# A fused attention and mixture-of-experts layer: the beginning rearranged, and the residual add taken from VectorE to TensorE and ScalarE

## The diff under test

The loads of x are split in five groups instead of four, and the weights are ordered by their first use, with semaphores of their own. VectorE normalises sequences 0 and 1 and GpSimd sequences 2 and 3, into a buffer of their own, by (x - mean) * rstd; ScalarE normalises only sequences 4 to 7. The shift for those is one instruction of VectorE for each group in place of one on ScalarE for each tile. Statistics of the first sequence come right behind the copy that makes `spread`; those of groups 2, 3 and 4 move into the steps. Five matmuls of warming become four at the start, and four more follow the first transpose. TensorE projects q ahead of k and v for sequences 2 to 7. ScalarE copies the transposed x ahead of the decays. The residual is a matmul of x with the identity, which accumulates in PSUM with the projection by Wo, and ScalarE copies the sum to `x1`.

```diff
@@ -14,11 +14,12 @@
 ST = CAP // P
 FT = F // P
 PAIRS = HD // 2
-GROUPS = ((0, TT), (TT, 2 * TT), (2 * TT, 4 * TT), (4 * TT, SEQS * TT))
+GROUPS = ((0, TT), (TT, 2 * TT), (2 * TT, 4 * TT), (4 * TT, 6 * TT), (6 * TT, SEQS * TT))
+EARLY = 4
 ROW = C + 2
 DROP = 8192.0
 OUT_ROWS = N + CAP
-WARM_START, WARM = 5, 18
+WARM_START, WARM = 4, 18
...
                 a, z = GROUPS[i]
                 sp.dma_start(xall[:, a:z, :], x_tiles[:, a:z, :]).then_inc(S[f"x_in{i}"], 16)
             load_x(0)
+            sp.dma_start(wk_s[:, :], wk).then_inc(S["w_kv"], 16)
+            sp.dma_start(wv_s[:, :], wv).then_inc(S["w_kv"], 16)
             load_x(1)
-            for dst, src in ((wk_s, wk), (wq_s, wq), (wg_s, wg), (wv_s, wv), (wgt_s, wgt), (wo_s, wo)):
-                sp.dma_start(dst[:, :], src).then_inc(S["weights"], 16)
-            sp.dma_start(router_rows[:, :], w_g).then_inc(S["w_router"], 16)
+            sp.dma_start(wgt_s[:, :], wgt).then_inc(S["w_gates"], 16)
+            sp.dma_start(wq_s[:, :], wq).then_inc(S["w_q"], 16)
+            sp.dma_start(wg_s[:, :], wg).then_inc(S["w_gates"], 16)
             load_x(2)
             load_x(3)
+            sp.dma_start(router_rows[:, :], w_g).then_inc(S["w_router"], 16)
+            sp.dma_start(wo_s[:, :], wo).then_inc(S["w_o"], 16)
+            load_x(4)
             for b in range(2):
                 sp.dma_start(w1[:, b, :], fc_rows[b * C:(b + 1) * C, :]).then_inc(w1_in[b], 16)
...
@@ -308,6 +314,12 @@
                            allow_small_or_imprecise_dtypes=True).then_inc(S["consts"], 1)
 
 
+            def norm_early(q):
+                pool.wait_ge(S["ln1_rs"], 6)
+                for n in range(q * TT, (q + 1) * TT):
+                    nc.gpsimd.tensor_scalar(xn_early[:, n, :], xall[:, n, :], ln1_mv[:, n, 0:1], ln1_rstd[:, n:n + 1],
+                                            ALU.subtract, ALU.mult).then_inc(S["xn23_ready"], 1)
+
             def read_out(q, b, j):
 
...
@@ -353,8 +365,12 @@
                 if within(s - 2, SEQS):
                     dispatch(s - 2, b, 0, 1)
                     dispatch(s - 2, b, 1, 1)
+                if s == -1:
+                    norm_early(2)
                 if within(s + 1, SEQS):
                     read_out(s + 1, o, 0)
+                if s == 0:
+                    norm_early(3)
                 if within(s, SEQS - 1):
                     norm_gate(s, b)
...
@@ -393,19 +409,15 @@
             def first_norms(i):
 
                 part = slice(*GROUPS[i])
-                act.wait_ge(S["ln1_ready"], i + 1)
+                act.wait_ge(S["ln1_mv"], GROUPS[i][1])
                 nc.scalar.activation(ln1_log[:, part], ln1_mv[:, part, 1], ACT.Ln, bias=eps_ln[:, 0:1]).then_inc(S["ln1_rs"], 1)
                 act.wait_ge(S["ln1_rs"], 2 * i + 1)
                 nc.scalar.activation(ln1_rstd[:, part], ln1_log[:, part], ACT.Exp, scale=-0.5).then_inc(S["ln1_rs"], 1)
-                act.wait_ge(S["ln1_rs"], 2 * i + 2)
-                for n in range(*GROUPS[i]):
-                    nc.scalar.activation(ln1_shift[:, n:n + 1], ln1_negmean[:, n:n + 1], ACT.Identity,
-                                         scale=ln1_rstd[:, n:n + 1]).then_inc(S["ln1_shift"], 1)
 
             def norm_x(q):
 
-                act.wait_ge(S["ln1_shift"], (q + 1) * TT)
-                if since(q, 1):
+                act.wait_ge(S["ln1_shift"], 1 if q * TT < GROUPS[3][1] else 2)
+                if since(q, EARLY + 1):
                     act.wait_ge(S["xT_ps"], q)
                 for t in range(TT):
...
@@ -505,6 +517,10 @@
                 nc.scalar.activation(r_o[:, :], den_log[:, :], ACT.Exp, scale=-0.5).then_inc(S["r_o"], 1)
 
 
+            def keep_x1(q, b):
...
                     exp_gap(s - 2)
                 if within(s + 1, SEQS):
                     gate_abs(s + 1)
-                if within(s + 2, SEQS):
+                if within(s + 2, SEQS) and s + 2 >= EARLY:
                     norm_x(s + 2)
                 if within(s + 1, SEQS):
                     gate_exp(s + 1)
+                if within(s - 1, SEQS):
+                    keep_x1(s - 1, o)
+                if within(s + 1, SEQS):
                     log_means(s + 1)
                     gate_log(s + 1)
                 if within(s - 1, SEQS):
                     log_var(s - 1)
                     norm_x1(s - 1)
-                if within(s + 1, SEQS):
+                if s == -1:
+                    first_norms(2)
+                    norm_kv(0)
+                if within(s, 2):
+                    first_norms(s + 3)
+                if within(s + 2, SEQS):
+                    copy_xn(s + 2, b)
+                if s == -2:
+                    first_norms(1)
+                if s == -1:
+                    decays(0, 0)
+                    sigmoid(0)
+                if within(s, SEQS - 1):
                     norm_kv(s + 1)
                     sigmoid(s + 1)
                     decays(s + 1, o)
-                if within(s + 2, SEQS):
-                    copy_xn(s + 2, b)
                 if s == SEQS - 1:
                     square_o(s, b)
...
@@ -576,8 +605,6 @@
                 if within(s + 2, SEQS):
                     square_q(s + 2, b)
                     copy_q(s + 2, b)
-                if s < 1:
-                    first_norms(s + 3)
             steps(step, SEQS)
 
...
@@ -669,27 +696,37 @@
                 for n in tiles:
                     dve.wait_ge(S["ln1_st"], n + 1)
                     nc.vector.bn_aggr(ln1_mv[:, n, :], ln1_st[:, n, :]).then_inc(S["ln1_mv"], 1)
-                part = slice(*GROUPS[i])
-                dve.wait_ge(S["ln1_mv"], GROUPS[i][1])
-                nc.vector.tensor_scalar(ln1_negmean[:, part], ln1_mv[:, part, 0], -1.0, None, ALU.mult).then_inc(S["ln1_ready"], 1)
-
-            first_stats(0)
-            first_stats(1)
-
-            dve.wait_ge(S["weights"], 6 * 16)
-            nc.vector.tensor_copy(wgt_x[:, :, :], wgt_s[:, :].unsqueeze(2).broadcast_to([P, HEADS, HD])).then_inc(S["setup"], 1)
-
-            dve.wait_ge(S["ident_ready"], 2)
-            nc.vector.tensor_copy(spread[:, :, :, :], ident[:, :].rearrange("p (h e) -> p e h", e=HD).unsqueeze(3)
-                                  .broadcast_to([P, HD, HEADS, HD])).then_inc(S["setup"], 1)
-            first_stats(2)
-            first_stats(3)
+
             def late_setup():
 
                 dve.wait_ge(S["consts"], 4)
                 for e in range(HD):
                     nc.vector.tensor_scalar(pick[:, e, :, e], mean_head[:, :].rearrange("p (h e) -> p h e", e=HD)[:, :, e],
                                             float(HD), None, ALU.mult).then_inc(S["setup"], 1)
+
+            def norm_early(q):
+                dve.wait_ge(S["ln1_rs"], 2 * q + 2)
+                for n in range(q * TT, (q + 1) * TT):
+                    nc.vector.tensor_scalar(xn_early[:, n, :], xall[:, n, :], ln1_mv[:, n, 0:1], ln1_rstd[:, n:n + 1],
+                                            ALU.subtract, ALU.mult).then_inc(S["xn01_ready"], 1)
+
+            def first_shift(i):
+                part = slice(*GROUPS[i])
+                dve.wait_ge(S["ln1_rs"], 2 * i + 2)
+                nc.vector.scalar_tensor_tensor(out=ln1_shift[:, part], in0=ln1_mv[:, part, 0], scalar=-1.0, in1=ln1_rstd[:, part],
+                                               op0=ALU.mult, op1=ALU.mult).then_inc(S["ln1_shift"], 1)
+
+            dve.wait_ge(S["ident_ready"], 2)
+            nc.vector.tensor_copy(spread[:, :, :, :], ident[:, :].rearrange("p (h e) -> p e h", e=HD).unsqueeze(3)
+                                  .broadcast_to([P, HD, HEADS, HD])).then_inc(S["setup"], 1)
+            first_stats(0)
+            norm_early(0)
+            first_stats(1)
+            late_setup()
+            norm_early(1)
+
+            dve.wait_ge(S["w_gates"], 2 * 16)
+            nc.vector.tensor_copy(wgt_x[:, :, :], wgt_s[:, :].unsqueeze(2).broadcast_to([P, HEADS, HD])).then_inc(S["setup"], 1)
 
             def log_sigmoid(q):
...
@@ -771,11 +808,6 @@
                 if since(q, 1):
                     dve.wait_ge(S["x1_ps"], q)
                 nc.vector.tensor_tensor(yT[:, :], OT[b][:, 0:T], r_silu[:, :], ALU.mult).then_inc(S["y_ready"], 1)
-
-            def residual(q, b):
-                dve.wait_ge(S["x1_ps"], q + 1)
-                nc.vector.tensor_tensor(x1[:, bass.ds(q * TT, TT), :], OT[b][:, 0:T].rearrange("p (t c) -> p t c", t=TT),
-                                        xall[:, bass.ds(q * TT, TT), :], ALU.add).then_inc(S["x1_ready"], 1)
 
             def second_stats(q):
...
@@ -857,13 +889,14 @@
                 nc.vector.tensor_tensor(slot[:, q, :, :], slot_f[:, :, :], off[:, :, :], ALU.add).then_inc(S["slot_ready"], 1)
 
             def step(s, b, o):
-                if s == -1:
-                    late_setup()
                 if s == 0:
                     dve.wait_ge(S["router_ps"], 1)
```

(66 more changed lines are left out.)

## The program it belongs to

```python
def attn(x, Wq, Wk, Wv, Wg, Wgt, Wo):        # x is (8, 256, 128)
    q, k, v = rmsnorm(x @ Wq), rmsnorm(x @ Wk), rmsnorm(x @ Wv)
    g = x @ Wg
    gt = log_sigmoid(x @ Wgt) / 16           # one decay for each head and row
    # for each head: S_t = exp(gt_t) * S_(t-1) + k_t^T v_t ; o_t = q_t S_t * scale
    o = chunk_gate_retention(q, k, v, gt, 32)
    return (silu(g) * rmsnorm(o)) @ Wo       # rmsnorm of o over each head
def ffn(x, w_g, c_fc, c_proj):
    logits = x @ w_g.T
    top_logits, top_idx = top_k(logits, 2)   # softmax of the two is their weight
    # rows go to expert slots in order, up to 640 for each expert
    h = square(relu(buf @ c_fc))             # 128 -> 512
    # h @ c_proj (512 -> 128), times the weight, summed over the two experts
x = x + attn(layernorm(x), ...)
x = x + ffn(layernorm(x), ...)
```

## Where the time went without the edit

| | us |
|---|---|
| median of three runs | 227.15 (227.07 to 229.18) |
| the profiled execution, its own time | 227.67 |
| the profiled execution, span of the trace | 225.9 |

### Its profile

How to read it: one execution, slowest core, us unless ns; L and a number is a source line. 1 busy time by engine, 2 the same in 40 slices (tenths; PEclk the granted TensorE clock), 3 DMA queues, 4 the chain that set the end, 5 groups by cost and what they waited for, 6 DMA issues and landing times.

```text
span 225.9 us, 3827 instructions
## 1 busy us (share of the span) xinstructions
PE 183.9 (81%) x1167; PEld 160.8 (71%) x1167; DVE 170.5 (75%) x510; ACT 120.0 (53%) x306; POOL 111.4 (49%) x121
## 2 busy tenths in 40 slices
PE   7739897997979798896964796998999899999300
PEld 5438685886858586784842685998999899999300
DVE  4688898999999999998966503765866857776843
ACT  4667587949679594945355203825426336244100
POOL 8004261526839394875736750053744736547700
PEclk9997999999999999997697589999999999999955
DMA  4899993000000000000001114333625616139667
GB/s 105 237 276 203 290 403 138 0 0 26 13 25 25 15 24 25 24 26 24 12 13 49 50 47 118 105 91 109 186 55 155 178 36 195 36 111 320 207 221 222
DMA packets 27700, 24.82 MB, mean 110 GB/s; under 512 B 2560, under 2 KB 22032, under 8 KB 27680
## 3 DMA queue, kind: packets, MB, share of 16 engines
q1 hardware_dynamic: 24032, 19.30, 30.5%
q0 software_dynamic: 2304, 4.24, 5.7%
q10 hardware_dynamic: 1344, 1.05, 1.4%
HBM read 12.44 MB, written 12.66 MB: 111 GB/s over the span
## 4 chain that ended last, share of the span: by engine, by line
PE 32%; DVE 31%; DMA 11%; ACT 10%; issue 9%; POOL 2%; POOLq 1%; DVEq 0%; SPq 0%; ACTq 0%
PE bank L1276 12%; DVE state L750 10%; PE wide L1247 9%; DMA xe<-slots 6%; DVE wide L737 5%; PE bank L1088 3%; PE bank L1234 2%; DVE qs L758 2%; POOL slots L339 2%; DVE zg_ls L700 2%; DMA own_in<-own 2%; PE bank L1089 2%; DVE v_lo L715 1%; DVE ln_st L783 1%; DVE log_sum L722 1%
## 5 line engine op out<-in xcount | busy, mean ns | idle before, releaser
L375 POOL DMA_INDIRECT pairs<-y,tags x30 | 29.3, 977 | 36.8 <-DVE y L986 31.6
L339 POOL DMA_INDIRECT slots<-rows,slot x32 | 31.8, 992 | 30.3 <-DVE slot L857 19.0
L318 POOL TENSOR_TENSOR qs<-state,qT 128x512 f32<-128x512 f32 x24 | 30.8, 1284 | 29.1 <-DVE state L750 28.3
L750 DVE TENSOR_TENSOR_SCAN state<-decay,wide 128x512 f32<-128x512 f32 x32 | 38.6, 1207 | 0.1
L1276 PE MATMUL bank<-w,h 128*128 128x128 f32 x320 | 37.3, 275 | 0.2 <-DVE h L961 0.2
L1276 PEld LDWEIGHTS bank<-w,h 128*128 128x128 f32 x320 | 36.7, 192 | 0.4 <-DVE h L961 0.4
L1129 PE MATMUL wide<-qs,pick 128*128 128x256 f32 x128 | 32.8, 388 | 0.4 <-DVE qs L758 0.4
L1129 PEld LDWEIGHTS wide<-qs,pick 128*128 128x128 f32 x128 | 24.0, 194 | 6.7 <-issue 3.1
L589 ACT CAST x_hi<-bank 128x384 fp32r<-128x384 f32 (+1 forms) x16 | 6.7, 423 | 36.3 <-PE bank L1234 36.3
L954 DVE TENSOR_TENSOR h<-h_relu 128x640 f32<-128x640 f32 x28 | 23.1, 823 | 3.3 <-ACT h_relu L602 2.9
L1114 PE MATMUL wide<-v_hi,spread 128*128 128x256 f32 x64 | 22.8, 377 | 2.8 <-DVE v_lo L715 2.5
(11 more groups left out here) (151 smaller groups left out, 413.7 us busy)
## 6 DMA issues: line engine op xcount, KB each, us to landing
slots<-empty_rows SPq DMA_DIRECT2D x8, 325.0 KB, 9.0
xe<-slots SPq DMA_DIRECT2D x8, 325.0 KB, 3.3
w<-L_ffn_c_fc SPq DMA_DIRECT2D x8, 256.0 KB, 3.9
w<-L_ffn_c_proj SPq DMA_DIRECT2D x8, 256.0 KB, 3.7
pair_in<-pairs SPq DMA_DIRECT2D x4, 512.0 KB, 5.9
pairs<-zero_rows SPq DMA_DIRECT2D x6, 320.0 KB, 6.8
own<-zero_rows SPq DMA_DIRECT2D x6, 320.0 KB, 7.6
own_in<-own SPq DMA_DIRECT2D x6, 256.0 KB, 3.7
```

Of the source, the lines that this page charges most:

```text
L318: nc.gpsimd.tensor_tensor(qs[:, j % 2, :].rearrange("p (e t) -> p e t", e=2), state[:, j % 2, :].rearrange("p (e t) -> p e t", e=2), qT[:, ...
L339: nc.gpsimd.indirect_dma_start(out=slots, out_offset=bass.IndirectOffsetOnAxis(ap=slot[:, q, t, c:c + 1].bitcast(u32), axis=0), in_=rows[: ...
L375: nc.gpsimd.indirect_dma_start(out=table, out_offset=bass.IndirectOffsetOnAxis(ap=tags[:, b, j, 1:2].bitcast(u32), axis=0), in_=y[:, b, j, ...
L750: nc.vector.tensor_tensor_scan(state[:, j % 2, :], decay[:, b, :], VE[j % 2], 0.0, ALU.mult, ALU.add).then_inc(S["scan_done"], 1)
```

## A guess before measuring

VectorE was taken to bound the attention steps. Residual 1.9 us plus beginning 2.7 us, less 0.3 us in the tail, summed to 4.3 us, so 227.15 becomes 222.9 us, range 220.6 to 225.6 us.

## Measured

The kernel now needs 2.7% less time.

The changed kernel took 223.07 us (median of four executions, 220.75 to 225.58); the kernel before, in the same comparison, 227.94 us. The ratio is 0.9734 with a 95% interval of 0.9673 to 0.9796: faster by 2.0 to 3.3%. The profiled execution took 223.97 us, with a span of 222.0 us against 225.9.

A forecast was written before the change was run, and what follows sets the result against it.

The forecast's parts named there:

- a residual taken off the engine that sets the pace: Attention steps: seven of eight residual adds leave VectorE's stream, 0.27 us a step, 1.9 us in all.
- 0.3 us lost in the tail: Last sequence: the added TensorE matmuls lie in its serial tail, minus 0.3 us.
- a shorter beginning: Start of the kernel: shorter ScalarE chain, earlier weights, moved statistics and earlier xnT copy, less GpSimd and statistics costs: 2.7 us.
- the bound of the steps: Attention steps, 56 to 72 us: VectorE sets the pace, busy 15.71 of 16.00 us; TensorE 14.34, ScalarE 12.87.
- the price of the add: VectorE's steps: the add takes 0.41 us, the next scan starts 0.34 us after it began; seven adds at most 2.4 us.
- a fuller TensorE: Attention steps: two added matmuls take TensorE from 90% to about 95% of a shorter step, so 0.27 us a step counted.
- ScalarE's copy of the transposed x: Beginning: xnT copied ahead of the decays, with K and V weights arriving alone and late statistics half moved, about 1 us.
- The first part: Ahead of the first transpose: ScalarE's shifts and normalisations, 0.49 + 0.89 us, become at most 0.41 us on VectorE: 1.0 us saved.
- those of the second 1.1: Beginning: the second sequence's 0.77 us and shifts of about 0.3 us leave ScalarE's chain, 1.1 us.
- weights, statistics and copy order 1.0: Beginning: K and V weights arriving alone, half the late statistics moved out, xnT copied ahead of the decays: about 1 us.
- where the prediction had 0.4: Beginning: GpSimd's fourth-sequence normalisation ahead of its gate product, and four statistics tiles in a full VectorE step, give 0.4 us back.
- The experts only started earlier: Expert stage, behind the attention steps: it only starts earlier, with no gain of its own in the sum.

## Review

### Why the prediction came out right in time, and where its steps missed

The prediction said 222.9 us (220.6 to 225.6), from a residual taken off the engine that sets the pace (1.9 us over the steps, 0.3 us lost in the tail) and a shorter beginning (2.7 us). Measured were 223.07 us against 227.94, ratio 0.9734. The direction and the bound of the steps (VectorE) were right. The terms were not: the residual and the tail were taken too favourably and a gain in every step was left out, so that the sum came within 0.2 us is partly luck. The gain forecast was 4.3 us; the medians differ by 4.9 us and the spans of the profiled executions by 3.9.

**The main cause is the new beginning with its new order, not the residual.** With the add put back on VectorE and all else of the change kept, the kernel took 223.64 us, ratio 0.9763. With the residual alone moved it took 226.89 us against 228.26, ratio 0.9942. The product of the two ratios, 0.971, fits the 0.9734 of the whole. In the traces the changed kernel is 2.34 us ahead when it starts to scan the third sequence, gains 2.16 us more over the next five steps (of about 0.41 us a step, 0.23 come with ScalarE's earlier copy of the transposed x and 0.18 with the residual), and is 4.50 us ahead at VectorE's last computation of slots.

**The residual was oversized: 0.18 us a step, not 0.27.** The prediction took the price of the add from the next scan's start, 0.34 us after the add's own, and took 0.07 us off it for a fuller TensorE. Moving it took a step from 12.90 to 12.72 us in the kernel before, and from 12.67 to 12.49 in the changed one. The price itself was too high. The scan reads what the product ahead of the add writes; with the add between them it started 0.94 us behind that product, without it 0.73 us. An independent instruction starts 0.60 us behind the same product (72.02 to 72.62 us), so a dependent one waits 0.13 us more, and the add had filled that: 0.34 less 0.13 is the 0.21 us measured here; the step as a whole shows 0.18. The Trainium skill says in "VectorE: DVE Perf Modes", section "The DRAIN you can't avoid", that the next operation waits until the pipe is empty, and that one which is not held back starts earlier. The traces agree: the independent one starts 0.09 us ahead of the 0.69-us product's recorded end, the dependent one 0.03 to 0.04 us behind it.

**A gain of 0.23 us a step was missing.** The prediction named ScalarE's copy of the transposed x, now ahead of the decays, but counted it in the beginning only. In the kernel before, that copy came behind four exponentials; k and v were then projected late, the square of k and v ended at 67.76 us, and the subtraction on VectorE that waits for it (`v_lo`), due at about 67.6, started at 67.85. With this one order changed in the kernel before, the step went from 12.90 to 12.67 us. VectorE showed 98% busy, and the wait still lay in the remaining 2%, once in every step.

**The beginning gained more and gave back more than the 2.7 us.** Up to the first scan the prediction's three parts (shifts and normalisations of the first sequence 1.0, those of the second 1.1, weights, statistics and copy order 1.0) add up to 3.1 us, and the first scan came 2.98 us earlier (16.42 to 13.44 us). The first part held: the first transposes came 0.94 us earlier, though VectorE's two normalisations took 0.60 us and not 0.41. How the other 2.04 us divide was not tried. At the second sequence the lead was 4.25 us, and most of the added 1.27 us is the clock: before, TensorE idled 2.54 us up to 13.40 us and 1.31 us up to 16.14 us, its granted clock then fell from 1.00 to 0.50, and the projections of k and v took 2.08 us (16.14 to 18.22) instead of 1.12. With matmuls of warming in those gaps of the kernel before, the clock stayed at 1.00 and the second sequence began 0.94 us earlier; the time fell to 227.19 us, ratio 0.9959. The Trainium skill describes in "TensorE: Matmul & The Clock Gate", Part 1, two clocks, 1.2 and 2.4 GHz, the choice between them made by TensorE's recent activity; these traces agree, with 0.50 after the gaps and 1.00 once they are filled.

Then 1.91 us of the lead were lost up to the third sequence, where the prediction had 0.4. The trace has two parts: VectorE waited 0.92 us for the gate product, which stood behind GpSimd's normalisation of the fourth sequence (1.57 us), and four tiles of statistics took 1.05 us of VectorE's time ahead of a scan (29.02 to 30.07 us). With the normalisation moved ahead, into GpSimd's idle time, the third sequence began 1.01 us earlier. The part of the statistics was not tried by itself. The net at the third sequence is 2.34 us, where 2.7 was forecast.

**The tail behind the last scan took back 1.2 us, where 0.3 was counted.** From the last scan to the last slots the kernel before needed 15.27 us, the changed one 16.49. With the add on VectorE it was 15.24 us; with the residual moved alone, 16.63. TensorE is at half clock in parts of this stretch, and that makes the moved residual dear. VectorE's last product with q in the changed kernel, from its timeline, and the granted clock around it (busy us by engine, clock in the third column from the end):

```profile
109.03 0.69 DVE L795 TENSOR_TENSOR qs<-state,qT 128x512 f32<-128x512 f32 x1 [1.02 <-PE wide L1173]
```

```profile
104.00:108.00 4.00, 4.00 (x17) 3.64 (x17) 3.66 (x8) 0.24 (x1) 3.64 (x4) 0.50 0.05 17
```

It waited 1.02 us for a reduction, which stands on TensorE behind the four matmuls of the residual and Wo; these took 1.70 us (105.81 to 107.51). At full clock the same path needed little more than before: from VectorE's product with the gate (`yT`) to the next statistics 2.08 us, against 1.90 in the kernel before. With GpSimd's normalisation of the fourth sequence moved ahead, the half clock fell later: VectorE had no such wait behind the last scan, but the path from `yT` took 3.00 us. So 0.2 us is the longer path, and about 1 us the added matmuls at half clock; with the add on VectorE the same product waited for nothing.

The kernel before pays for a half clock too, only ahead of its last scan. VectorE in the eighth sequence of the kernel before, and the clock there:

```profile
107.74 0.25 DVE L800 MAX8 top<-bank 128x8 f32<-128x8 f32 x2 [1.31 <-PE bank L1160]
```

```profile
104.00:108.00 4.00, 3.35 (x12) 2.99 (x13) 2.69 (x7) 2.12 (x7) 3.22 (x3) 0.58 0.10 33
```

That wait of 1.31 us accounts for most of the 1.22 us by which the changed kernel's lead grows inside this sequence, and its own tail then loses as much. From the first scan of the eighth sequence to the last slots both took 23.16 us, the changed kernel with the add on VectorE 22.37, and the one with GpSimd's earlier normalisation 22.62. Why the clock falls at one place or the other was not tried.

**The experts only started earlier, and the clock took a share there too.** In the chain that ended last, the first expert's first group of twelve matmuls took 3.11 us in the changed kernel and 1.81 in the kernel before; the lead of 4.5 us at the last slots became 3.9 us of span. The four executions of the changed kernel lie in the order of their granted clock: spans of 219.0, 220.4, 222.0 and 223.8 us at mean clocks of 0.952, 0.943, 0.936 and 0.933. That spread of 4.8 us is nearly as wide as the range that was forecast.

### What to carry to other kernels

Price an instruction on a full engine by the distance between its neighbours with and without it, not by its own length or the next start: if it stands between a write and its reader, it hides part of that wait. Look through a repeated step of a "98% busy" engine for the one start that has a gap ahead of it, and follow it back; here one copy, placed earlier on an engine with room, gave more a step (0.23 us) than taking an instruction of 0.41 us off the full engine (0.18 us). When two kernels share a stretch of low clock, take their distance at a point behind it in both. When work is moved to a less busy engine, check what stands behind it in that engine's order, and whether the engine runs at half clock where the work is on the path.

### What the runs showed of the hardware

- On VectorE a dependent instruction started 0.73 us behind a product of 0.69 us, an independent one 0.60 us behind it.
- TensorE's granted clock fell to half after two idle stretches of 2.54 and 1.31 us, close behind one another, in the kernel before; eight matmuls of 256 columns in them kept it at full.
- GpSimd's two normalisations of 128x128 took 1.57 us at 26 us and 2.15 us at 20 us; VectorE's took 0.60 us for two. Why GpSimd took longer at 20 us was not tried.
